# Attention values weighted in batches of eight slots instead of four, with ten probability buffers

**Profiler page.** One profiled execution on the slowest core, in us unless ns is written; L12 is line 12 of the kernel. 1 busy time (PEld: TensorE's weight loads), 2 busy tenths in 40 slices (PEclk: granted clock), 3 DMA queues, 4 the chain that ended last, 5 costly groups with the idle time before them and its releaser, 6 DMA issues.

```text
span 743.9 us, 10541 instructions
## 1 busy us (share of the span) xinstructions
PE 585.8 (79%) x3639; PEld 398.4 (54%) x3644; DVE 508.2 (68%) x964; ACT 379.2 (51%) x651; POOL 242.6 (33%) x206
## 2 busy tenths in 40 slices
PE   5988899999998996498543985765920989779997
PEld 1355566666665663282422432222810858579997
DVE  3335788888887762687944578999489573467776
ACT  2324666666665665073241457665562314546664
POOL 7031530999700000033200000444040001069995
PEclk9999999999999999599785897887875999999999
DMA  8579144674665331804450000000000099000000
GB/s 230 83 111 123 15 52 60 72 81 59 72 68 71 98 77 50 285 5 87 114 170 1 0 0 1 0 0 0 1 0 0 7 426 424 21 0 1 1 2 16
DMA packets 33040, 53.71 MB, mean 72 GB/s; under 512 B 11870, under 2 KB 26946, under 8 KB 30794
## 3 DMA queue, kind: packets, MB, share of 16 engines
q1 hardware_dynamic: 30748, 52.88, 32.5%
q10 hardware_dynamic: 2240, 0.16, 0.2%
HBM read 37.01 MB, written 1.10 MB: 51 GB/s over the span
## 4 chain that ended last, share of the span: by engine, by line
PE 46%; DVE 30%; ACT 8%; DMA 6%; issue 4%; SPq 3%; ACTq 1%; DVEq 1%; POOL 0%; POOLq 0%
PE PS L641 9%; PE PS L633 8%; PE PS L658 7%; DVE y L1704 5%; DVE EB L1746 4%; PE PS L871 3%; PE PS L882 3%; DMA qst<-rows 3%; DVE euc L1892 2%; DVE h_part L1874 2%; DVE hw L1893 2%; ACT h_part L1108 2%; PE PS L618 2%; PE PS L579 1%; DVE euc L1891 1%
## 5 line engine op out<-in xcount | busy, mean ns | idle before, releaser
L1500 DVE TENSOR_REDUCE mxp<-PS 128x1 f32<-128x1024 f32 x128 | 150.5, 1219 | 39.4 <-PE PS L633 39.0
L1099 ACT ACTIVATE prob<-PS 128x512 f32<-128x512 f32 x256 | 139.1, 595 | 74.8 <-PE PS L641 74.3
L641 PEld LDWEIGHTS PS<-qst,kst 128*128 128x128 f32 x512 | 74.4, 188 | 42.1 <-ACT prob L1099 31.9
L641 PE MATMUL PS<-qst,kst 128*128 128x256 f32 x512 | 91.8, 299 | 6.5 <-ACT prob L1099 3.5
L633 PE MATMUL PS<-kst,qst 128*128 128x512 f32 x256 | 74.2, 410 | 5.5 <-DVE mxp L1500 2.8
L1442 POOL TENSOR_TENSOR AM<-AM,EB 128x4096 f32<-128x4096 f32 x4 | 35.4, 8860 | 130.1 <-ACT EB L1207 130.1
L658 PE MATMUL PS<-prob,vst 128*17 128x256 f32 x1024 | 67.7, 382 | 0.9 <-ACT prob L1099 0.9
L1006 PE MATMUL PS<-z_part,gu_part 128*128 128x256 f32 x432 | 60.4, 291 | 1.8 <-POOL gu_part L1452 1.6
L1704 DVE MAX8 y<-Asc 128x8 f32<-128x128 f32 x256 | 50.9, 292 | 9.4 <-ACT Asc L1182 9.4
L1006 PEld LDWEIGHTS PS<-z_part,gu_part 128*128 128x128 f32 x432 | 54.8, 194 | 2.5 <-POOL gu_part L1452 1.4
L633 PEld LDWEIGHTS PS<-kst,qst 128*128 128x128 f32 x256 | 42.8, 190 | 19.5 <-issue 7.9
(11 more groups left out here) (360 smaller groups left out, 1060.8 us busy)
## 6 DMA issues: line engine op xcount, KB each, us to landing
kst<-k_hi SPq DMA_DIRECT2D x32, 256.0 KB, 6.6
gup<-in_gupT_dram SPq DMA_DIRECT2D x4, 2048.0 KB, 24.5
kst<-k_lo SPq DMA_DIRECT2D x16, 256.0 KB, 8.5
down<-in_downT_dram SPq DMA_DIRECT2D x4, 1024.0 KB, 26.5
ctxT<-in_ctxT_dram SPq DMA_DIRECT2D x6, 512.0 KB, 6.3
ctxn<-in_ctx_dram SPq DMA_DIRECT2D x1, 3072.0 KB, 11.4
opart<-ostage SPq DMA_DIRECT2D x128, 16.0 KB, 2.2
ctxT<-in_ctxT_dram SPq DMA_DIRECT2D x1, 2048.0 KB, 9.5
```

Source lines behind the costliest of these rows:

```text
L641: last = nc.tensor.matmul(bank(4 + j % 2)[:, u * T:(u + 1) * T], kst[:, h // 2 % STACKS, (2 * j + u) * P:(2 * j + u + 1) * P], qst[:, h % ...
L1099: nc.scalar.activation(prob[:, i % BUFS, :], bank(4 + i % 2), ACT.Exp, scale=HD ** -0.5)\
L1500: nc.vector.reduce_max(mxp[:, n, s:s + 1], PS[:, 2 * (s % 2):2 * (s % 2) + 2, :].rearrange("p a b -> p (a b)"), AX).then_inc(S("s_free"), 1)
```

**Old kernel.**

| | us |
|---|---|
| median of 3 runs | 749.59 (744.32 to 752.44) |
| the profiled execution | 745.74 |
| its span | 743.9 |
| TensorE busy in the span | 585.8 (79%) |
| VectorE busy | 508.2 (68%) |
| ScalarE busy | 379.2 (51%) |

**Reference program.**

```python
q = (x @ Wq).reshape(B, N, HEADS, hd).transpose(0, 2, 1, 3)
k = (context @ Wk).reshape(B, M, HEADS, hd).transpose(0, 2, 1, 3)
v = (context @ Wv).reshape(B, M, HEADS, hd).transpose(0, 2, 1, 3)
scores = jnp.einsum('bhid,bhjd->bhij', q, k) * scale
attn = jax.nn.softmax(scores, axis=-1)
out = jnp.einsum('bhij,bhjd->bhid', attn, v)
...
return out @ Wo
```

**Modification.** Eight slots are weighted in one go, after slots 7 and 15, in place of four after slots 3, 7, 11 and 15. There are ten probability buffers in place of eight; ten does not divide the 16 slots of a head, so the buffer index now counts through all heads. The rest of the order is as it was.

```diff
-BUFS = 8
+BUFS = 10
 SLOTS = 16
 STACKS = 3
-BATCH = 4
+BATCH = 8
...
                     last = nc.tensor.matmul(bank(6 + par)[b:b + HD + 1, 0:T], vst[:, kt, p * 2 + par, :],
-                                            prob[:, j % BUFS, u * T:(u + 1) * T],
+                                            prob[:, ((2 * p + par) * SLOTS + j) % BUFS, u * T:(u + 1) * T],
                                             start=(kt < GROUPS), stop=(kt >= KT - GROUPS))
...
-                    nc.scalar.activation(prob[:, i % BUFS, :], bank(4 + i % 2), ACT.Exp, scale=HD ** -0.5)\
+                    nc.scalar.activation(prob[:, (2 * SLOTS * p + i) % BUFS, :], bank(4 + i % 2), ACT.Exp, scale=HD ** -0.5)\
```

**Outcome.** Change in run time: +2.1%.

| | before | after |
|---|---|---|
| median of 4 runs, us | 749.09 (744.32 to 752.44) | 764.95 (763.05 to 765.94) |
| the profiled execution, us | 745.74 | 763.05 |
| its span, us | 743.9 | 761.2 |
| first start of the transposed scores (L641), us | 77.33 | 77.26 |
| last copy of a head's output (L1540), us | 293.75 | 313.04 |

The changed kernel takes 1.0214 times as long (95% interval 1.0153 to 1.0274), 15.9 us by the medians. The last two lines of the table bound the loop that was changed: it went from 216.4 to 235.8 us, 19.4 us more. What lies behind the loop is the same program in all the kernels of this document, and it took between 448.2 and 454.7 us in the traces of the kernels with whole work (450.2 before, 448.2 after).

The account below looks back on a forecast made before the run. TensorE was taken to set the loop's pace, interleaved so ScalarE is never late. Losing 0.6 and 0.9 us in a head's halves, less 0.4 hidden, gave 1.1 us a head, 17 us over 16 heads: 765 us, between 755 and 772.

Parts of the forecast that it names:

- The two intervals that it worked out: Loop's second half: next scores about 1.6 us after the pair, before 1.87; first half: VectorE's maxima leave no gain.
- two sizes in the sum: Per head in the loop: 1.5 us lost, and 0.4 us won back by hiding the DMA wait.
- Taking 0.98 us of weighting from behind slot 11 shortens that stretch by only about 0.25 us.: Second half of a head: exponentials holding two PSUM banks delay the next scores; loss about 0.6 us.
- In the first half nothing is gained, since VectorE's maxima come last there.: First half of a head: the row of maxima already waits for VectorE (0.22 us idle); about 0.9 us lost.
- Joining two batches spares 0.1 us.: TensorE's weighting in the loop: joining two batches was estimated to spare 0.1 us of drain.
- The later start of the second half hides the wait for the DMA of the row of maxima, 7.1 us, 0.4 us a head.: Second half of a head: its later start hides the row's DMA wait, 7.1 us over 16 heads.
- The sum: 1.5 us lost in each of 16 heads, 0.4 of them hidden, 17 us.: Whole loop: a net loss of 1.1 us a head, 17 us for 16 heads, all on the path setting the end.
- The forecast's other side: TensorE in the loop: 32 fewer changes at 0.5 us each, waits hidden behind chunks; about 742 us. Faster by over 1%: 0.08.

**Why the prediction was right.**

It gave 765 us, between 755 and 772; measured were 764.95 us. The two intervals that it worked out came out as forecast. The near-exact total is luck: two sizes in the sum were off, in opposite directions, one cost had no term, and the part of the program behind the loop, which no kernel here changed, varied by 6.5 us from trace to trace.

The main cause: with eight slots weighted at once, TensorE sends ScalarE no scores for 1.85 us, in which ScalarE has two exponentials (1.09 us) to do, as there are two PSUM banks for scores. Around slots 3 and 11 of the 16 slots of a head, where the weighting used to stand, TensorE then has to go at the pace of the exponentials and of VectorE's maxima, so that moving 0.98 us of weighting away shortens one of these stretches by 0.24 us and the other by nothing. A head takes 14.56 us in place of 13.22, and the loop over the 16 heads 235.8 us in place of 216.4. It isn't the buffers: ten buffers with batches of four took 747.57 us, the time of before. It isn't that eight slots in a row run more slowly on TensorE: they take 1.85 us against twice 0.98. With half the work of ScalarE and VectorE and all of TensorE's, eight slots at once cost 0.45 us a head in place of 1.34, and 4.2 us of loop in place of 19.4. That two banks are what binds is read from the waits; no run gave the scores a third bank.

The lines of the kernel before on which the two stretches rest:

```profile
200.92 2.35 DVE L1500 TENSOR_REDUCE mxp<-PS 128x1 f32<-128x1024 f32 x2 [0.42 <-PE PS L633]
...
201.18 0.67 PE L641 MATMUL PS<-qst,kst 128*128 128x256 f32 x4
...
203.53 0.60 PE L649 MATMUL PS<-ident,mx 128*1 128x128 f32 x4
...
208.16 0.66 PE L641 MATMUL PS<-qst,kst 128*128 128x256 f32 x4
...
210.31 1.09 PE L633 MATMUL PS<-kst,qst 128*128 128x512 f32 x4
```

Point by point:

- **Taking 0.98 us of weighting from behind slot 11 shortens that stretch by only about 0.25 us.** It did so by 0.24: from the scores of slots 12 and 13 to the chunks of slot 13 (L633, the scores from which VectorE takes the maxima) it took 2.15 us before (208.16 to 210.31) and 1.91 us after, with the scores of slots 14 and 15 waiting for exponentials. This half of a head lost 0.5 us where 0.6 was forecast (it took 6.20 or 6.29 us in turn before, and takes 6.75 us after). One small wait had not been counted: at slot 9 the chunks had waited for VectorE in nearly every head, 16 waits with 7.1 us in all, and after the change only twice, for 3.4 us. With only the second half of each head changed that wait stayed, and a head took 13.79 us, 0.57 more.
- **In the first half nothing is gained, since VectorE's maxima come last there.** From the scores of slots 4 and 5 to the small matmul of the maxima it took 2.35 us before (201.18 to 203.53) and, to 0.01 us, after, and VectorE's two reductions (2.35 us) fill nearly all of that time in both; the half head went from 6.96 to 7.83 us, 0.87 lost where 0.9 was forecast. With only this half changed, a head took 14.03 us, 0.81 more, and the kernel 753.87 us.
- **Joining two batches spares 0.1 us.** It spares 0.11: 1.85 us for eight slots, 0.98 for four.
- **The later start of the second half hides the wait for the DMA of the row of maxima, 7.1 us, 0.4 us a head.** The wait went, but this term of the sum was about twice too large. The 7.1 us count each of three waits twice, as the lines below show for one of them. The wait had sat in the four heads from the tenth to the thirteenth: they took 14.05 us each before, where the nine heads before them took 13.22, so it cost 3.3 us, and that is what was won back. These four lost 0.5 us each, and the nine before them 1.34.

```profile
211.59 0.53 PEld L641 LDWEIGHTS PS<-qst,kst 128*128 128x128 f32 x4 [0.62 <-DMA qst<-rows]
211.60 0.74 PE L641 MATMUL PS<-qst,kst 128*128 128x256 f32 x4 [0.19 <-DMA qst<-rows]
```

- **The sum: 1.5 us lost in each of 16 heads, 0.4 of them hidden, 17 us.** The loop lost 19.4 us: 2.3 until the first head's output, 12.1 in the next nine heads, 2.1 in the four after them, and 2.9 in the last two. The loss of a head was taken 0.16 us too large (1.34 in steady heads), what is hidden 3.8 us too large, and a lower clock of TensorE had no term: it cost 1.4 us in the first head and 1.5 us in the last batch, as the last section shows. Without the clock the last two heads lost only 0.7 us each. So without these 2.9 us the loop would have lost 16.5 us: the first two errors nearly cancelled. The part behind the loop took 450.2 us in the trace before and 448.2 in the one after, and that brought the whole time back to the forecast.
- **The forecast's other side, that waits would hide behind the chunks and 32 changes between kinds of work would save 0.5 us each, was wrong on both counts.** Joining two batches saves 0.11 us, and with the chunks spread so that TensorE has one in each pair of slots, the kernel still took 758.18 us: ScalarE was then busy all through the stretch between batches and idle for 2.10 to 2.87 us around each batch.

The gap that repeats in every head is what the Trainium skill speaks of in Perfetto Trace Analysis, section Optimization Strategy: consistent bubbles "can mean there isn't enough SBUF/PSUM for the next tile to be allocated (buffer count, tile sizes)". The trace agrees for PSUM as far as the waits go, with 0.41 us of waiting for a bank at 208.77, though no run added a bank. For SBUF it doesn't: the two added probability buffers moved nothing (747.57 us).

The same page, section Identifying the Most-Contended Engine, warns that the busy share of matmuls is no good measure of how near TensorE is to its limit. The trace agrees. Between 100 and 130 us TensorE was busy for 29.99 of 30 us before, and yet, with the same work for it and half of ScalarE's and VectorE's, a head took 12.93 us in place of 13.22. After the change it was busy for 27.64 of 30 us, 8% less, while a head grew by 10%.

**What to carry to other kernels.**

Where one engine feeds another through few buffers, don't judge a batch by the switches it saves, but by how long it leaves the other engine without work: that time must fit into what is queued, here two exponentials of 1.09 us together behind a batch of 1.85 us. Work placed between two steps of a handshake (here scores, exponential, bank free again) is nearly free as long as the handshake takes its time anyway; take it out, and measure from start to start how much the stretch shrinks (0.24 and 0.00 us here, for 0.98 us moved). More buffers behind the scarce ones (ten of SBUF behind two banks of PSUM) only make the longer batch possible and don't pay for it. And before a wait is put into a sum, see whether the sum of waits counts it once for the weight loads and once for the matmuls.

**What was not expected of the hardware.**

In two places of the loop TensorE fell to the lower of its two clocks, where the kernel before kept the higher one. In the changed kernel ScalarE set the pace of the last head, and TensorE was busy for only part of the stretch ahead of the last batch. The stretches around it (from:to us, length, busy us and instructions of TensorE, its weight loads, VectorE, ScalarE and GpSimd, the granted clock, share and rate of the DMA), and the last batch in the timeline:

```profile
306.00:309.00 3.00, 2.16 (x10) 1.19 (x8) 0.00 (x0) 2.80 (x6) 0.00 (x0) 1.00 0.67 177
309.00:311.00 2.00, 1.50 (x16) 0.66 (x20) 0.00 (x0) 1.74 (x2) 0.00 (x0) 0.55 0.06 4
311.00:313.00 2.00, 2.00 (x21) 0.64 (x14) 0.00 (x0) 0.00 (x0) 0.00 (x0) 0.59 0.00 0
```

```profile
309.50 3.44 PE L658 MATMUL PS<-prob,vst 128*17 128x256 f32 x32 [0.69 <-ACT prob L1099]
```

A batch that takes 1.92 us at a granted clock of 1.00 (2.4 GHz) took 3.44 us here, at 0.55 to 0.59, which is mostly the 1.2 GHz level. The kernel before had the clock at 1.00 through its last batch. So had the kernel with only the second half of each head changed, though it too weights eight slots last, behind the same wait of 0.69 us: that batch took 1.92 us. So the long last batch doesn't bring the lower clock by itself, and what made the difference isn't shown.

In the first head the clock fell as well, to 0.74 between 82 and 86 us and 0.83 between 86 and 90, where before it stayed at 1.00. From the small matmul of the maxima to the batch behind it, the same work took 3.54 us (84.20 to 87.74) in place of 2.12 (84.28 to 86.40). With only the first half changed the clock fell there too (0.57 between 86 and 90 us); with only the second half changed it stayed at 1.00 from 78 to 98 us. Where the clock fell behind a wait, the work after it took longer too: 1.4 and 1.5 us here.
